# Output low halves and the negation of the maxima on GpSimd instead of VectorE, in a group norm and attention kernel

### Which function is being tuned?

```python
# x: (8, 384, 32, 32) f32; 8 heads of 48; tokens N = 1024
h = group_norm(x, 32 groups, eps 1e-5)          # no affine part
qkv = tokens(h) @ w_qkv.T                        # 384 -> 3 x 384
attn = softmax(q @ k.T * 48 ** -0.5)             # 1024 x 1024 per head
out = (attn @ v) @ w_proj.T + b_proj
return x + out
```

### What was edited?

`out_low` moves from VectorE to GpSimd for all halves but the last, which VectorE keeps, one period earlier. `half_maxima` moves to GpSimd for all halves but the first, with a wait of VectorE's next-but-one half on it and one of GpSimd on the row's turn. `low_by_dve` gives VectorE 57 residuals instead of 50 and GpSimd 71 instead of 78: VectorE leaves out one odd step in 16 instead of one in 8. GpSimd's `divide` comes one step earlier.

```diff
--- before.py
+++ after.py
@@ -120,8 +120,11 @@
     HIGHS = [(kind, i) for _, kind, i in AUX if kind in ("qk", "v")]
 
 
+    KEYS_PAIR = 5
+
     def low_by_dve(g):
-        return g % 2 == 1 and (g // 2 % 4 != 2 or g >= STEPS - FIRST)
+
+        return g % 2 == 1 and (g // 2 % 8 != KEYS_PAIR or g >= STEPS - HS)
 
     def lows_before(g):
 
@@ -838,15 +841,16 @@
                 dve.wait_ge(sm_full, 2 * k + 2)
                 if k >= 2:
                     dve.wait_ge(sm_free, k - 1)
+                if nt == 0 and n >= 2:
+                    dve.wait_ge(max_ready, n - 1)
                 nc.vector.tensor_tensor_reduce(pair_max[:, k % 2, :], sm_ps[1][:], excess[:, k % 2, :], 1.0, LEAST, ALU.add, ALU.max,
                                                max_row[:, n % 2, nt:nt + 1]).then_inc(sm_free, 1)
 
-            def half_maxima(n):
-
-                dve.wait_ge(sm_free, QT * (n + 1))
-                if n == 0:
-                    dve.wait_ge(dve_step, first_zeros)
-                nc.vector.tensor_scalar(first_neg[:, :, FIRST_SHIFT] if n == 0 else max_neg[:, n % 2, :], max_row[:, n % 2, :], -1.0 / SHIFT_UNIT, P_GAIN / SCALE / SHIFT_UNIT,
+            def first_maxima():
+
+                dve.wait_ge(sm_free, QT)
+                dve.wait_ge(dve_step, first_zeros)
+                nc.vector.tensor_scalar(first_neg[:, :, FIRST_SHIFT], max_row[:, 0, :], -1.0 / SHIFT_UNIT, P_GAIN / SCALE / SHIFT_UNIT,
                                         ALU.mult, ALU.add).then_inc(max_ready, 1)
 
             def p_low(g):
@@ -872,9 +876,11 @@
                 nc.vector.tensor_tensor(o_n[:, n % 2], o_sum[:, n % 2],
                                         o_den[:, n % 2, :].unsqueeze(2).to_broadcast([P, QT, D]), ALU.mult).then_inc(on_ready, 1)
 
-            def out_low(n):
+            def last_out_low():
+                n = HALVES - 1
                 u, half = divmod(n, NH)
                 dve.wait_ge(ohi_ready, n + 1)
+                dve.wait_ge(olo_ready, n)
                 q, c = slice(half * QT, (half + 1) * QT), slice(u * D, (u + 1) * D)
                 nc.vector.tensor_tensor(o_lo[:, q, c], o_n[:, n % 2], o_hi[:, q, c], ALU.subtract).then_inc(olo_ready, 1)
 
@@ -957,7 +963,7 @@
             dve.wait_ge(dve_step, w_power(PROJ))
             nc.vector.tensor_tensor(out_scale[:], w_up[:, V:V + 1], w_up[:, PROJ:PROJ + 1], ALU.mult)
 
-            for s in range(FIRST_PERIOD, FIRST + STEPS + LAG + DRAIN + 2, 2):
+            for s in range(FIRST_PERIOD, FIRST + STEPS + LAG + DRAIN, 2):
                 g = s - FIRST
                 for kind, i in AUX_IN_PERIOD.get(s - 2, []):
                     if kind == "max_turn":
@@ -973,8 +979,8 @@
                         last_divide()
                 if 0 <= s < STEPS:
                     block_max(s // 2)
-                    if s % NT == NT - 2:
-                        half_maxima(s // NT)
+                    if s == NT - 2:
+                        first_maxima()
                 if s % NT == 0 and 0 < s // NT - 1 < HALVES:
                     row_copy(s // NT - 1)
                 for f in (g - 2, g - 1):
@@ -985,11 +991,10 @@
                         aux_out(kind, i)
                 if 0 <= s < STEPS - HS and s % HS == HS - (4 if s < HS else 6):
                     key_differences(s // HS + 1)
-                half = half_done(g, 4)
-                if half is not None:
-                    if half == HALVES - 1:
-                        last_copy(0)
-                    out_low(half)
+                half = half_done(g, 3)
+                if half == HALVES - 1:
+                    last_copy(0)
+                    last_out_low()
             last_sum(0, 0)
             last_sum(0, 1)
             last_copy(1)
@@ -1039,14 +1044,33 @@
                 nc.gpsimd.tensor_tensor(o_n[:, n % 2], o_sum[:, n % 2],
                                         o_den[:, n % 2, :].unsqueeze(2).to_broadcast([P, QT, D]), ALU.mult).then_inc(on_ready, 1)
 
-            for g in range(STEPS + 1):
+            def out_low(n):
+                u, half = divmod(n, NH)
+                pool.wait_ge(ohi_ready, n + 1)
+                q, c = slice(half * QT, (half + 1) * QT), slice(u * D, (u + 1) * D)
+                nc.gpsimd.tensor_tensor(o_lo[:, q, c], o_n[:, n % 2], o_hi[:, q, c], ALU.subtract).then_inc(olo_ready, 1)
+
+            def half_maxima(n):
+                pool.wait_ge(sm_free, QT * (n + 1))
+                if n >= 3:
+                    pool.wait_ge(row_turned, n - 2)
+                nc.gpsimd.tensor_scalar(max_neg[:, n % 2, :], max_row[:, n % 2, :], -1.0 / SHIFT_UNIT, P_GAIN / SCALE / SHIFT_UNIT,
+                                        ALU.mult, ALU.add).then_inc(max_ready, 1)
+
+            for g in range(STEPS + 6):
+                s = FIRST + g
+                if s < STEPS and s % NT == NT - 2:
+                    half_maxima(s // NT)
                 if g < STEPS and not low_by_dve(g):
                     r = g % PRING
                     pool.wait_ge(p_ready, g // 2 + 1)
                     nc.gpsimd.tensor_tensor(p_lo[:, r, :], p_f[:, r, :], p_hi[:, r, :], ALU.subtract).then_inc(plo_pool, 1)
-                half = half_done(g - 1, 1)
+                half = half_done(g, 1)
                 if half is not None and half < HALVES - 1:
                     divide(half)
+                half = half_done(g, 4)
+                if half is not None and half < HALVES - 1:
+                    out_low(half)
 
 
 def build_program(nc, x_shape, wqkv_shape, wproj_shape, bias_shape):
```

### Where does the old version spend its time?

How to read it: one execution, slowest core, us unless ns; L and a number is a source line. 1 busy time by engine, 2 the same in 40 slices (tenths; PEclk the granted TensorE clock), 3 DMA queues, 4 the chain that set the end, 5 groups by cost and what they waited for, 6 DMA issues and landing times. The chain is left out here.

```text
span 222.1 us, 4854 instructions; the slowest of 8 cores (217.4 to 222.1 us)
## 1 busy us (share of the span) xinstructions
PE 187.3 (84%) x1832; PEld 96.2 (43%) x1832; DVE 164.3 (74%) x361; ACT 130.6 (59%) x210; POOL 110.1 (50%) x123
## 2 busy tenths in 40 slices
PE   0079979999989896989698969796986999699994
PEld 0064436534635352545264525253443344344651
DVE  3669995756687878787858888667778588778363
ACT  2068563566785867576648748375767388556210
POOL 7000394015672828172827574637588276749200
PEclk9999996999999999999879999678899599999999
DMA  5980035411120200000333010000000000000015
GB/s 142 285 280 2 1 89 137 100 48 34 24 56 0 56 0 4 1 0 3 89 99 84 26 30 0 3 2 3 0 0 3 0 3 2 0 3 4 0 73 211
DMA packets 6655, 10.55 MB, mean 47 GB/s; under 512 B 1512, under 2 KB 2664, under 8 KB 6632
## 3 DMA queue, kind: packets, MB, share of 16 engines
q1 hardware_dynamic: 6632, 10.25, 16.1%
HBM read 3.93 MB, written 1.57 MB: 25 GB/s over the span
## 5 line engine op out<-in xcount | busy, mean ns | idle before, releaser
L1046 POOL TENSOR_TENSOR p_lo<-p_f 128x512 f16<-128x512 f32 x78 | 89.4, 1160 | 75.0 <-ACT p_f L680 75.0
L680 ACT ACTIVATE p_f<-score_ps 128x1024 f32<-128x1024 f32 x64 | 65.3, 1020 | 6.3 <-PE score_ps L539 6.3
L841 DVE CUSTOM_DVE_ANT_0 pair_max<-sm_ps,excess 128x512 bf16<-128x512 f32 x64 | 44.0, 687 | 22.8 <-ACT excess L703 16.2
L703 ACT ACTIVATE excess<-sm_ps 128x512 f32<-128x512 f32 x64 | 38.2, 597 | 36.6 <-PE sm_ps L509 35.6
L555 PEld LDWEIGHTS o_ps<-v_sb,p_f 128*128 128x128 bf16 x512 | 39.8, 101 | 18.5 <-issue 12.4
L855 DVE TENSOR_TENSOR p_lo<-p_f 128x512 f16<-128x512 f32 x50 | 46.6, 935 | 1.5 <-ACT p_f L680 1.5
L555 PE MATMUL o_ps<-v_sb,p_f 128*128 128x97 f16 x512 | 47.1, 210 | 0.0
L557 PE MATMUL o_ps<-v_sb,p_lo 128*128 128x49 f16 x512 | 45.4, 191 | 0.0
L539 PE MATMUL score_ps<-qk,kx 48*128 48x512 f16 x128 | 41.2, 400 | 0.0
L533 PE MATMUL score_ps<-qx,kx 112*128 112x512 f16 (+1 forms) x128 | 40.5, 399 | 0.4 <-DVE v_sb L811 0.4
L557 PEld LDWEIGHTS o_ps<-v_sb,p_lo 128*128 128x128 f16 x512 | 39.5, 98 | 0.8
(11 more groups left out here) (137 smaller groups left out, 280.1 us busy)
## 6 DMA issues: line engine op xcount, KB each, us to landing
p_f<-w_qkv_t SPq DMA_DIRECT2D x3, 576.0 KB, 9.7
x_res<-x SPq DMA_DIRECT2D x6, 256.0 KB, 5.7
out<-x_res SPq DMA_DIRECT2D x6, 256.0 KB, 2.1
qk<-qk SPq DMA_DIRECT2D x12, 96.0 KB, 2.3
qx<-qk SPq DMA_DIRECT2D x11, 96.0 KB, 2.3
kx<-qk SPq DMA_DIRECT2D x11, 96.0 KB, 2.3
wp_st<-w_proj_t SPq DMA_DIRECT2D x1, 576.0 KB, 11.6
qx<-qk SPq DMA_DIRECT2D x5, 64.0 KB, 2.0
```

The lines of the kernel that those rows point to most:

```text
L680: nc.scalar.activation(p_f[:, r:r + 2, :].rearrange("p r n -> p (r n)"), score_all[:, b * HALF:(b + 2) * HALF], ACT.Exp, scale=SCALE)\
L703: nc.scalar.activation(excess[:, k % 2, :], sm_ps[0][:], ACT.Relu).then_inc(excess_ready, 1)
L841: nc.vector.tensor_tensor_reduce(pair_max[:, k % 2, :], sm_ps[1][:], excess[:, k % 2, :], 1.0, LEAST, ALU.add, ALU.max, max_row[:, n % 2, ...
L1046: nc.gpsimd.tensor_tensor(p_lo[:, r, :], p_f[:, r, :], p_hi[:, r, :], ALU.subtract).then_inc(plo_pool, 1)
```

### How fast was the old version?

| | before |
|---|---|
| median of 3 runs (lowest to highest) | 223.19 us (222.92 to 227.96) |
| the profiled execution: its time | 224.01 us |
| its span, slowest core (all cores) | 222.1 us (217.4 to 222.1) |
| granted TensorE clock, slowest core (all cores) | 0.946 (0.946 to 0.984) |
| busy: TensorE, VectorE, ScalarE, GpSimd | 187.3, 164.3, 130.6, 110.1 us |

### What was predicted before the run?

TensorE's stream of products was taken as the bound, dense except for 14.9 us of waits for block maxima; saving a third gave 223.2 - 4.7 = 218.5 us, 8 times in 10 between 213.5 and 223.0.

### Faster or slower?

Change in run time: -8.2%.

| | before | after |
|---|---|---|
| median of 4 runs | 223.64 us | 205.06 us (203.81 to 206.11) |
| ratio | | 0.918, 95% interval 0.910 to 0.925 |
| the profiled execution: its time | 224.01 us | 205.50 us |
| its span, slowest core (all cores) | 222.1 us (217.4 to 222.1) | 203.6 us (199.4 to 203.6) |
| granted TensorE clock, slowest core (all) | 0.946 (0.946 to 0.984) | 0.966 (0.966 to 0.991) |

The change took 18.6 us off, four times the gain that was forecast. Some runs are slow ones, such as that of 227.96 us among the four before; the medians count them and the ratios do not, and without it the median before is 223.19 us and the gain 18.1 us. Nearly all of the gain lies in the attention loop.

The account below looks back on a forecast made before the run.

Parts of the forecast that it names:

- VectorE's order, not its load, sets these gaps: TensorE's 14 stops for VectorE's block maximum, 14.9 us from 50 to 200 us, come from the order of VectorE's operations.
- The longest run falls from 3.9 us to about 2.3: VectorE's longest run between two block maxima shortens so, as the residual leaves the period of the key differences.
- kept the key differences at 1.15 us: VectorE's key differences, between two block maxima, were listed at 1.15 us, with no shortening claimed.
- 14.9 us of gaps, of which I take a third, 4.7 us: TensorE's waits for the block maximum, 50 to 200 us: a third is saved, giving 223.2 - 4.7 = 218.5 us.
- waits for ScalarE and the issue of TensorE's own work: In TensorE's gaps for the maximum, these were to replace part of each gap; no separate size given.
- 15 low halves of about 1.15 us: Output low halves taken off VectorE; with 15 negations of 0.23 us, some 20 us of its work.
- the 500 of the forecast: Each low half on GpSimd should take 0.5 us, by its divide of the same shape; 7.5 us for 15.
- GpSimd's load is no limit: GpSimd loses 8.1 us of residuals, gains 7.5 us of low halves and 15 tiny operations; 54 us idle in 130.
- the forecast's way to the slower side: Late GpSimd residuals make TensorE wait about 0.5 us in each of 15 halves: 228 us; slower by over 2% 0.06.
- The tail gives nothing: The last half is handled as before, so the kernel's tail brings no gain.
- The negations, counted at 0.23 us each: 15 negations of the halves' maxima taken off VectorE, part of some 20 us removed there.

### Why was the prediction right in its mechanism and wrong in its size?

The main cause of the measured 18.6 us: TensorE no longer stops for VectorE's block maximum. The waits of its weight loads for that maximum fell from 22.6 us to 3.6 on the slowest cores (23.1 to 3.5 on core 3), since VectorE's run of operations between two maxima, where the key differences stand, shrank from 3.8 us to 2.3 or less.

**"VectorE's order, not its load, sets these gaps": right.** With the output's low halves left on VectorE and only moved one period later, the time fell from 224.0 to 212.8 us and those waits from 23.1 to 10.0 us on core 3, though VectorE was busy only 3.7 us less. With the low halves alone moved to GpSimd VectorE was as busy as in the changed kernel (148.7 and 147.9 us), and the time was 209.6 us and not 205.1. The parts do not add up: the low halves alone on GpSimd gave 14.4 us, the rest of the change without them (the residuals' new place, the negations, the earlier divide) 12.7, all together 18.6. Each shortens the same runs.

**"The longest run falls from 3.9 us to about 2.3": right as the longest around the key differences,** by the timeline 3.8 to 2.3. The forecast kept the key differences at 1.15 us. With the residuals' new place they took 0.42 us in the median, and in three heads the run was 1.7 us; that part of the gain was not foreseen.

**"14.9 us of gaps, of which I take a third, 4.7 us": wrong, and this is the step that failed,** in three ways.
- The base was too small. 14.9 us is TensorE's row of products, whose idle time starts only when the overlapping products under way have ended. The row of its weight loads has the same stops at 22.6 us. The Trainium skill, "Perfetto Trace Analysis", section "Identifying the Most-Contended Engine", says that the busy share of the matmul row is no good measure of how close TensorE is to its limit, because pipelined products look smaller in the trace, and names the busy share of the weight loads as one of two better ones. The trace agrees, also for the sum of these stops: 14.9 us in the one row, 22.6 in the other.
- The share was too small, and it rested on no row. Not a third of the stops went but 19.0 of 22.6 us, five sixths. The forecast put waits for ScalarE and the issue of TensorE's own work in their place. Neither came: from 50 to 200 us the changed kernel has no wait of TensorE that is put down to ScalarE, and "issue" ahead of the products with the values fell from 11.9 to 8.1 us. What came was a DMA wait of 4.4 us on the slowest core (3.1 on core 3); the wait for GpSimd's residuals rose by only 1.0.
- The clock was left out. The slowest core had a granted clock of 0.946 before and 0.966 after. In the kernel before, core 3 and core 4 had nearly the same stops (23.1 and 22.6 us) and their spans differed by 4.7 us at clocks of 0.984 and 0.946. By span times (1 - clock) the change gained 12.0 - 6.9 = 5.1 us of clock on the slowest cores. That is an upper estimate, since the same formula gives 8.5 us for the 4.7 us between cores 3 and 4.

**"15 low halves of about 1.15 us": right as a duration, but its reason was missed.** 0.34 us was its shortest time; the rest was waiting while GpSimd formed residuals. In the kernel before, each of the 13 low halves of 1.08 to 1.20 us began while GpSimd formed a residual and ended about 0.2 us behind it; the three of 0.34 to 0.36 us began when it formed none. With a one-input operation put in its place each took 0.55 us, always, and the kernel fell from 224.0 to 212.2 us with the low half in its old place in VectorE's order. The Trainium skill, "SBUF — State Buffer", section "Who interferes with whom", says that a VectorE instruction with two SBUF inputs contends with a GpSimd instruction that reads SBUF, over ports that one of them locks, and that one with a single input outside the two-port modes does not. The trace agrees, with 1137 ns in the median for the subtraction and 548 for the one-input operation in its place. On GpSimd, where it stands in one program with the residuals, the low half took 546 ns in the median and 671 in the mean, and not the 500 of the forecast.

**"GpSimd's load is no limit": right.** Its idle time in front of residuals fell from 54 us to 21, and TensorE's wait for it stayed near 6 us. So the forecast's way to the slower side, 228 us by late residuals, did not come about. **"The tail gives nothing": right,** 18.7 and 18.6 us from the last scores to the end. The negations, counted at 0.23 us each, were worth nothing that can be measured: with them back on VectorE the changed kernel takes 205.8 us against 205.1.

### What carries over to other kernels?

Where an engine in the middle of a chain feeds the bound one, list what stands in its program between two of the results that are waited for, and shorten or split the longest run; here a new order gave 11 us with no operation removed. Read the size of a stop of TensorE from the row of its weight loads, and do not cut the gain down to a share for waits that no row shows; here 19.0 of 22.6 us went. If an operation's shortest time lies far below its median, as 0.34 against 1.14 us, ask what the other engine runs at the time before treating the median as its cost.

### What did the runs show of the hardware?

The clock followed the stops, though not each of them. In the kernel before, slowest core (window: us, TensorE busy, weight loads, VectorE, ScalarE, GpSimd, each with its count, then granted clock, DMA share, GB/s):

```profile
137.50:140.00 2.50, 2.01 (x22) 0.87 (x22) 2.50 (x4) 1.98 (x4) 2.50 (x3) 1.00 0.00 0
140.00:142.50 2.50, 1.52 (x17) 1.09 (x18) 1.67 (x7) 0.89 (x1) 2.34 (x3) 0.62 0.00 0
142.50:145.00 2.50, 2.50 (x20) 0.83 (x18) 0.94 (x3) 0.85 (x2) 0.00 (x0) 0.50 0.03 7
145.00:147.50 2.50, 2.50 (x17) 0.77 (x15) 1.54 (x4) 1.02 (x3) 1.04 (x1) 0.51 0.01 3
147.50:150.00 2.50, 2.50 (x42) 1.51 (x40) 1.97 (x4) 2.47 (x5) 1.04 (x1) 1.00 0.00 0
```

Behind a stop at about 140 us the engine ran near 1.2 GHz (0.50) for some 7 us, with 17 to 20 products in 2.5 us where the stretch behind has 42, though of another mix. On core 3 of the same kernel one window with 3.20 us busy of 5 was followed by a fall and another was not:

```profile
145.00:150.00 5.00, 3.20 (x44) 1.53 (x40) 4.48 (x9) 4.37 (x7) 4.36 (x5) 1.00 0.00 0
150.00:155.00 5.00, 5.00 (x46) 2.42 (x45) 2.82 (x8) 1.75 (x3) 1.93 (x3) 0.66 0.01 3
...
165.00:170.00 5.00, 3.20 (x44) 1.53 (x41) 4.33 (x9) 3.21 (x6) 4.88 (x5) 1.00 0.02 3
170.00:175.00 5.00, 5.00 (x68) 2.56 (x67) 3.93 (x10) 4.06 (x8) 2.27 (x3) 1.00 0.00 0
```

Why the one cost the clock and the other did not stays open; the clock could not be set apart from the stops in these runs.

An operation of VectorE with two inputs waited for a residual that GpSimd had begun before it. Two low halves of the changed kernel with the low halves back on VectorE, first VectorE's lines, then GpSimd's at the same times:

```profile
72.30 1.20 DVE L883 TENSOR_TENSOR o_lo<-o_n,o_hi 128x192 f16<-128x192 f32 x1
135.66 0.34 DVE L883 TENSOR_TENSOR o_lo<-o_n,o_hi 128x192 f16<-128x192 f32 x1
```

```profile
72.04 1.24 POOL L1062 TENSOR_TENSOR p_lo<-p_f 128x512 f16<-128x512 f32 x1 [1.71 <-ACT p_f L683]
135.81 1.09 POOL L1062 TENSOR_TENSOR p_lo<-p_f 128x512 f16<-128x512 f32 x1 [0.62 <-ACT p_f L683]
```

The first began 0.26 us behind GpSimd's residual and ended 0.22 us after it; the second began 0.15 us ahead of one and took 0.34 us. The key differences did the same in the kernel before: the six of 1.15 us began while GpSimd formed a residual, the two of 0.42 us when it formed none. GpSimd's operations can grow as well: its divide took 0.50 us in the median in the kernel before and 0.95 in the changed one.

The changed kernel has one long stop left, which the faster loop brought to light. A row of maxima stands in the one DMA queue behind the copies that lay out later heads: the queue issues almost without a break from 99.66 us, about 0.6 us each and one of 1.99, and reaches this row at 113.56. TensorE waits 4.4 us for it, and then runs near half clock:

```profile
110.00:115.00 5.00, 0.99 (x20) 0.64 (x17) 2.45 (x6) 1.65 (x3) 3.75 (x4) 0.79 0.34 81
115.00:120.00 5.00, 4.75 (x33) 2.74 (x33) 1.66 (x4) 1.83 (x3) 1.56 (x2) 0.53 0.21 59
```

In the kernel before the same row went out at 117.39 us and nothing waited for it. Sending it ahead of the copies was not tried.
